# Two transformer blocks after a first one, run in token halves: attention of one half between the MLP of the other

## The edit

- After block 0, attention of one half (4 tiles) alternates with fc1 and fc2 of the other half in every engine's program (`attention_and_mlp`); between two such stretches come the norms and qkv that feed the next (`next_norms`). The rotation runs once per half (`rotate(k)`, called with the MLP of block 1). The MLP of block 0's first half runs inside the last steps of its attention; the MLP of the third block's second half runs alone at the end.
- Norms work on pairs of tiles. The normalised tile is written by ScalarE (`apply`), with mean times rstd prepared on GpSimd; before, VectorE wrote it. The modulation's first product is written back to PSUM.
- Block 0's loop is one step longer in its pipeline: values are weighed on GpSimd two steps after their scores and summed on VectorE three steps after. It takes more of the chain (`CH_L0`), and the exponential begins at step 3. Its sums and the wide operands of the exponential are read from PSUM banks where they came from SBUF.
- The weights of the rotation are loaded in eight pieces into buffers idle at the time, so the buffers for the products of queries and keys are free earlier; the generators run at steps 0 and 1 of the loop.
- Each PSUM bank has one role. fc2 has one bank (Y) where it had two, and waits for the gate product of the tile before; block 0's sums have one (S) where they had two.

```diff
...
+CH_L0 = ((2, 1, 2), (2, 1, 2), (2, 1, 2), (2, 2, 3), (2, 1, 2), (2, 1, 2), (2, 1, 2),
+         (1, 1, 2), (1, 1, 2), (1, 1, 2), (1, 1, 1), (0, 0, 1))
...
+EXPM_FIRST = {3: 0, 4: 2, 5: 4, 6: 6, 7: 8}
+EXPM_SECOND = {3: 1, 4: 3, 5: 5, 6: 7, 7: 9}
...
-        prod_slot = [prod_qk, hT_flat[:, 0:NP]]
-        prod_pv = [hT_flat[:, NP:2 * NP], kexp_flat[:, NP:2 * NP]]
...
+        prod_slot = [vexp_flat[:, VHALF:VHALF + NP], kexp_flat[:, 0:NP]]
+        prod_pv = [kexp_flat[:, NP:2 * NP], kexp_flat[:, 2 * NP:3 * NP]]
+        o_heads = kexp_flat[:, 3 * NP:3 * NP + 2 * D].rearrange("p (i f) -> p i f", i=2)
...
-        FC2_BANK = (6, 3)
-        QKV_FIRST = (T, T, HT)
...
-        O_BANK = (2, 3, 3)
...
+        F, Y, S, TQ, TK, O, CH = (0, 1), 2, 3, 4, 5, 6, 7
+        EX = (TQ, TK)
...
+            def generators(r):
+                if r == 0:
+                    pe.wait_ge(ld_rot, 16 * B * 2)
...
+                for kc in range(2):
+                    k = C + 1 - kc
+                    for q in range(B):
+                        mm = pe.matmul(ps[32 * q:32 * q + 32, F[r], :], sT[0:k, kc, :], rotw[r * B + q][0:k, kc, :],
+                                       start=kc == 0, stop=kc == 1)
+                mm.then_inc(v_ps, 1)
...
+            def sum_products(t, steps):
+
+                pe.wait_ge(qk_prod, t + 1)
+                if t == 0:
+                    pe.wait_ge(qkv_sb, T)
+                else:
+                    pe.wait_ge(sub_done, t)
...
+                        chain(share(steps, d, DH - 1))
+                mm.then_inc(s_ps, 1)
...
+            def fc2(n, t):
+                pe.wait_ge(gelu_done, 2 * MC * n + MC * (t // HT + 1))
...
+                    pe.wait_ge(gated2, T * n + t)
...
+                for m in range(MC):
+                    rows = P if m < MC - 1 else R + 1
+                    mm = pe.matmul(ps[:, Y, 0:D], hT[0:rows, m, t * P:(t + 1) * P],
+                                   w2[0:rows, n % 2, m, :], start=m == 0, stop=m == MC - 1)
+                mm.then_inc(m_ps, 1)
...
+            def rotate(h):
...
+            for st in range(L0_END):
+                ch = CH_L0[st]
+                if st in EXPM_FIRST:
+                    expm(EXPM_FIRST[st], ch[0])
+                else:
+                    chain(ch[0])
+                if 0 <= st - 4 < T - 1:
+                    o_transpose(0, st - 4)
...
+                else:
+                    chain(ch[1])
+                if 0 <= st - 4 < T - 1:
+                    project(0, st - 4)
+                if st == 0:
+                    generators(0)
+                if st == 1:
+                    generators(1)
                     modulation(2)
                     gates_by_sequence(2)
-
...
+                    ln2_transpose(0, 0)
+                if st == T + 1:
+                    ln2_transpose(0, 1)
+                    fc1(0, 0, 0)
+                    fc1(0, 0, 1)
+                if st == T + 2:
+                    fc1(0, 0, 2)
+                    fc1(0, 0, 3)
+                    fc1(0, 0, 4)
+                if st == T + 3:
+                    for t in range(HT):
+                        fc2(0, t)
+                if st in EXPM_SECOND:
+                    expm(EXPM_SECOND[st], ch[2])
+                else:
+                    chain(ch[2])
+            o_transpose(0, T - 1)
+            project(0, T - 1)
+            ln2_transpose(0, 2)
+            ln1_transpose(1, 0)
+            ln1_transpose(1, 1)
...
+            def attention_and_mlp(n, h, m, k):
...
+                qk_transpose(0)
+                fc1(m, k, 0)
+                qk_transpose(1)
+                fc1(m, k, 1)
+                scores(0)
+                fc1(m, k, 2)
+                scores(1)
+                probs_transpose(0)
+                fc1(m, k, 3)
+                scores(2)
+                probs_transpose(1)
+                values(0)
+                fc1(m, k, 4)
+                scores(3)
+                probs_transpose(2)
+                values(1)
+                o_transpose(n, t0)
+                fc2(m, u0)
+                probs_transpose(3)
+                project(n, t0)
+                values(2)
+                fc2(m, u0 + 1)
+                o_transpose(n, t0 + 1)
+                values(3)
+                project(n, t0 + 1)
+                fc2(m, u0 + 2)
+                o_transpose(n, t0 + 2)
+                fc2(m, u0 + 3)
+                project(n, t0 + 2)
+                o_transpose(n, t0 + 3)
+                project(n, t0 + 3)
+                if m == 1:
+                    rotate(k)
+
+            def next_norms(n1, h1, n2, h2):
+
+                ln2_transpose(n2, 2 * h2)
+                ln1_transpose(n1, 2 * h1)
+                ln1_transpose(n1, 2 * h1 + 1)
+                project_qkv(n1, HT * h1)
+                project_qkv(n1, HT * h1 + 1)
+                ln2_transpose(n2, 2 * h2 + 1)
+                project_qkv(n1, HT * h1 + 2)
+                project_qkv(n1, HT * h1 + 3)
+
+            attention_and_mlp(1, 0, 0, 1)
+            next_norms(1, 1, 1, 0)
+            attention_and_mlp(1, 1, 1, 0)
+            next_norms(2, 0, 1, 1)
+            attention_and_mlp(2, 0, 1, 1)
+            next_norms(2, 1, 2, 0)
+            attention_and_mlp(2, 1, 2, 0)
...
+            def skew():
+
+                v.wait_ge(ex_v, 1)
+                v.tensor_tensor(pair_banks(), pair_banks(),
+                                sgn[:].unsqueeze(1).to_broadcast([P, PAIRS, R]), ALU.mult).then_inc(a_ps, 1)
+                v.wait_ge(a_ready, 1)
+                for buf, c, i in ((pol, cf[7], 0), (EF[:, 0], cf[4], 1), (low, 1.0, 2)):
+                    ins = v.scalar_tensor_tensor(out=buf, in0=pair_banks(), scalar=c, in1=eye(i),
+                                                 op0=ALU.mult, op1=ALU.add)
+                ins.then_inc(ex_dve, 1)
...
+            def gate2(n, t):
+                v.wait_ge(m_ps, T * n + t + 1)
+                v.tensor_tensor(delta[:, t, :], ps[:, Y, 0:D], gates[:, n, t, 1, :],
+                                ALU.mult).then_inc(gated2, 1)
...
+            def weigh_heads(t):
+
+                prod = prod_pv[t % 2].rearrange("p (h d k) -> p h d k", h=HEADS, d=DH)
+                acc = ps[:, Y, 0:D].rearrange("p (h d) -> p h d", h=HEADS)
+                for i in range(2):
+                    v.wait_ge(pv_prod, 2 * t + i + 1)
+                    hs = slice(HC * i, HC * i + HC)
+                    ins = v.tensor_reduce(acc[:, hs], prod[:, hs], AX.X, ALU.add)
+                link(ins)
+                if t >= 2:
+                    v.wait_ge(o_stored, 16 * B * (t - 1))
+                v.tensor_tensor(o_heads[:, t % 2].rearrange("p (h d) -> p h d", h=HEADS), acc,
+                                rinv[:, t % 4, :].unsqueeze(2).to_broadcast([P, HEADS, DH]),
+                                ALU.mult).then_inc(heads_out, 1)
+
...
+            for st in range(L0_END):
+                ch = CH_L0[st]
+                chain(ch[0])
+                if st in EXPM_FIRST:
+                    expm(EXPM_FIRST[st])
+                if 1 <= st <= T:
+                    sum_probs(st - 1)
+                if st == T - 1:
+                    ln2_stats(0, 0)
+                chain(ch[1])
+                if st < T:
+                    shift_scores(0, st)
+                if 0 <= st - 4 < T - 1:
+                    gate1(0, st - 4)
+                if st == T:
+                    ln2_stats(0, 1)
+                if 0 <= st - 3 < T:
+                    weigh_heads(st - 3)
+                if st == 1:
                     modulation(2)
-                    chain(1)
-
+                if st == 2:
+                    skew()
+                if st == T:
+                    ln2_modulate(0, 0)
+                if st == T + 1:
+                    ln2_modulate(0, 1)
+                if st == T + 3:
+                    ln2_stats(0, 2)
+                    for t in range(HT):
+                        gate2(0, t)
+                chain(ch[2])
+                if st in EXPM_SECOND:
+                    expm(EXPM_SECOND[st])
...
+            def rotated(k):
+                for t in range(HT * k, HT * k + HT):
+                    v.wait_ge(d_ps, t + 1)
+                    v.tensor_tensor(x[:, t, :], x[:, t, :], ps[:, (Y, S)[t % 2], 0:D], ALU.add).then_inc(x_rot, 1)
+
+            def next_norms(n1, h1, n2, h2):
+                ln2_stats(n2, 2 * h2)
+                gate1(n2, HT * h2 + 3)
+                if n1 == 2:
+                    rotated(h1)
+                ln1_stats(n1, 2 * h1)
+                ln1_stats(n1, 2 * h1 + 1)
+                ln2_modulate(n2, 2 * h2)
+                ln2_stats(n2, 2 * h2 + 1)
+                ln1_modulate(n1, 2 * h1)
+                ln1_modulate(n1, 2 * h1 + 1)
+                ln2_modulate(n2, 2 * h2 + 1)
...
+            def apply(g, done):
+                for t in (2 * g, 2 * g + 1):
```

(148 more changed lines are left out.)

1326 lines of the change are left out of this document (612 added, 714 removed).

## The program it belongs to

```python
x = L0(x, c)      # norm, modulate, attention over the 16 HEADS of one token, proj, gate; norm, modulate, MLP 576, gelu, gate
x = L1(x, c)      # the same block, but attention over the 32 tokens of a sequence, with norms of q and k per head
x = L2(x, c)      # U = qr(P); R = expm(skew(silu(c) @ W.T + b)), 64x64 per sequence; x + (xU R - xU) U^T
x = L3(x, c)      # the block again, attention over tokens, tanh gelu
# shift, scale and gate of each block: silu(c) @ ada_w + ada_b
```

## The kernel as it stood

| | |
|---|---|
| time, median of 3 runs | 519.64 us (519.1 to 521.04) |
| profiled execution | 519.76 us, span 517.9 us |
| PE busy | 377.2 us (73%), 3153 matmuls |
| PEld busy | 254.4 us (49%) |
| DVE busy | 339.2 us (65%) |
| ACT busy | 118.8 us (23%) |
| POOL busy | 167.5 us (32%) |
| chain of waits that ended last | DVE 44%, PE 40%, issue 7%, ACT 4%, DMA 2%, POOL 2% |
| granted TensorE clock, mean | 0.825 |

### Profiler output for the unedited kernel

The page is one execution under the profiler, slowest core; times in us unless marked ns, Lnnn a source line. Parts: engine busy times, 40 slices in busy tenths (PEclk is TensorE's granted clock), DMA queues, the critical chain, the costliest instruction groups (busy, mean ns, idle before and its releaser), DMA issues.

```text
span 517.9 us, 8372 instructions
## 1 busy us (share of the span) xinstructions
PE 377.2 (73%) x3153; PEld 254.4 (49%) x3153; DVE 339.2 (65%) x1134; ACT 118.8 (23%) x198; POOL 167.5 (32%) x167
## 2 busy tenths in 40 slices
PE   3599963563748687646989786586799757887797
PEld 3345642452636566532358543354338533455337
DVE  6635189989989988656577857875753353665311
ACT  1021100200002022121200036863120304763130
POOL 3200754843829756105002237012002014052103
PEclk9997596967869887757985586699999958998699
DMA  9945760001001010200000300000000000000001
GB/s 234 191 103 124 149 135 2 6 7 11 8 7 13 6 13 9 19 6 2 1 0 2 85 0 1 0 3 1 1 1 1 0 0 2 1 4 1 0 1 46
DMA packets 28152, 15.50 MB, mean 30 GB/s; under 512 B 21856, under 2 KB 26544, under 8 KB 28032
## 3 DMA queue, kind: packets, MB, share of 16 engines
q1 hardware_dynamic: 28112, 14.97, 14.0%
HBM read 13.15 MB, written 1.81 MB: 29 GB/s over the span
## 4 chain that ended last, share of the span: by engine, by line
DVE 44%; PE 40%; issue 7%; ACT 4%; DMA 2%; POOL 2%; SPq 0%; DVEq 0%; POOLq 0%; ACTq 0%
PE ps L289 9%; PE ps L290 7%; PE ps L659 6%; PE ps L301 4%; PE ps L432 3%; DVE kexp L986 3%; DVE fcol L725 3%; PE ps L552 2%; DVE xn L850 2%; PE ps L523 2%; DVE ps L713 2%; DVE fcol L710 2%; DVE rowmax L953 2%; DVE piv L709 2%; DVE RD L743 2%
## 5 line engine op out<-in xcount | busy, mean ns | idle before, releaser
L1276 POOL TENSOR_TENSOR x<-x,delta 128x144 f32<-128x144 f32 x48 | 23.7, 495 | 154.8 <-DVE delta L1008 95.6
L301 PE MATMUL ps<-W,const 64*64 64x66 f32 x128 | 17.2, 268 | 48.7 <-DVE W L728 47.3
L289 PE MATMUL ps<-xmT,w 128*128 128x512 f32 (+1 forms) x60 | 35.5, 676 | 8.3 <-DVE xmT L865 8.3
L301 PEld LDWEIGHTS ps<-W,const 64*64 64x64 f32 x128 | 12.4, 166 | 59.3 <-DVE W L728 54.9
L659 PE MATMUL ps<-w,hT 128*128 128x144 f32 (+1 forms) x240 | 41.1, 339 | 0.0
L1206 ACT ACTIVATE probs<-probs 128x512 f32<-128x512 f32 (+1 forms) x24 | 13.5, 561 | 110.2 <-DVE probs L957 100.0
L659 PEld LDWEIGHTS ps<-w,hT 128*128 128x128 f32 (+1 forms) x240 | 38.0, 231 | 1.3 <-issue 0.8
L1339 POOL COPY vexp<-qkv 32x144 f32<-32x144 f32 x64 | 24.1, 377 | 44.2 <-ACT qkv L1157 40.5
L432 PE MATMUL ps<-const,xn 128*72 128x128 f32 x96 | 19.5, 372 | 23.2 <-DVE xn L850 19.5
L1315 POOL TENSOR_TENSOR kexp<-qkv 128x2304 f32<-128x2304 f32 x4 | 22.5, 5632 | 36.8 <-PE ps L365 36.8
L1157 ACT COPY qkv<-ps 128x432 f32<-128x432 f32 x24 | 12.2, 517 | 96.6 <-PE ps L290 96.6
(11 more groups left out here) (168 smaller groups left out, 898.9 us busy)
## 6 DMA issues: line engine op xcount, KB each, us to landing
gates<-gate_scratch SPq DMA_DIRECT2D x12, 288.0 KB, 5.6
kexp<-rot_w_dram SPq DMA_DIRECT2D x1, 2560.0 KB, 19.2
w<-fc_w_dram SPq DMA_DIRECT2D x6, 360.0 KB, 21.0
hT<-ada_w_dram SPq DMA_DIRECT2D x3, 540.0 KB, 7.0
wq<-qkv_w_dram SPq DMA_DIRECT2D x3, 270.0 KB, 4.5
x<-x_in_dram SPq DMA_DIRECT2D x1, 576.0 KB, 3.7
o_scratch<-kexp SPq DMA_DIRECT2D x32, 18.0 KB
o<-o_scratch SPq DMA_DIRECT2D x8, 72.0 KB, 1.9
```

What stands on the lines that cost most here:

```text
L289: pe.matmul(dst, lhs(0, k0), rhs(0, k0), start=True, stop=False)
L301: mm = pe.matmul(ps[0:R, 7, ROW2 * i:ROW2 * i + stop - k], ident[0:R, k + i:k + i + 1].to_broadcast([R, R]), src[:, k:stop], start=True, s ...
L1276: g.tensor_tensor(x[:, t, :], x[:, t, :], delta[:, t % 4, :], ALU.add).then_inc(done, 1)
```

## A guess before measuring

The prediction took VectorE to bound block 0's attention and TensorE to be nearest to a bound afterwards. Block 0 ending near 218 us plus 243 us for the rest gave about 461 us, range 430 to 498.

## On the chip

Change in run time: +9.7%.

The changed kernel took 572.65 us (median of 4 runs, 567.58 to 577.12) against 520.34 us: ratio 1.0973, 95% interval 1.0893 to 1.1054. The run of 577.12 us was in a slow state, and the ratio goes by the other three. It is slower by some 51 us, where 461 us was forecast.

What follows compares the result with a forecast made beforehand.

Steps and rivals of the forecast that it cites:

- block 0 with half of its MLP ends at 218 us: First regime, bound by VectorE: block 0 was to end near 218 us with half of its MLP inside.
- the rest takes 243 us: Second regime, after block 0: 243 us, with two serial rotations and a lone last half MLP inside.
- VectorE's work in block 0: Block 0: about 25 us of VectorE saved, 40 us of chain put into the loop, about 147 us in all.
- The wide steps of the exponential: Block 0: four steps of 6.4 us, reading PSUM instead of SBUF, each to save about 5 us of VectorE.
- The earlier start: First 70 us of the kernel: GpSimd's products start sooner, which should give back about 12 us.
- at its present share of busy time: Block 0: VectorE's about 147 us of work at its busy share before the change would take 160 us.
- TensorE busy 84% from there on: After block 0: MLP matmuls between attention steps raise TensorE's busy share from 78% to 84%, giving 243 us.
- the two rotations and the lone last half of an MLP: After block 0: serial stretches counted inside the 243 us, with no time of their own.
- The way to the other side: Whole kernel: fixed orders block one another, TensorE 70% busy for 291 us, block 0 ends near 232: 523 us; slower 0.09.

## Looking back

### Why the prediction was wrong

**The cause, outright.** The forecast was a sum of two terms: block 0 with half of its MLP ends at 218 us, and the rest takes 243 us. The profiled run of the changed kernel needed 274 us and 292 us, so both terms were too small, by 56 and by 49 us. Block 0's loop is held by two rings of waits (a ring is a chain of steps on several engines that comes back to its start), which taking work off VectorE does not shorten, and its pipeline is two steps deeper. In the rest, loads of ScalarE's activation tables and serial stretches, neither of which had a term of its own, leave TensorE idle.

Against the kernel before, the loss shows in one cut. Both kernels begin the second block's attention near 315 us. By then TensorE has been busy 218.4 us before and 187.7 us after: block 0 gave up work and gained no time by it. From there the kernel before needs 203 us and the changed one 251 us. These 48 us are the whole difference between the two profiled spans (517.9 and 565.8 us). After the cut TensorE is busy 25 us more, since half of block 0's MLP and half of the second block's qkv were put off to there, and idle 23 us more.

**Right: VectorE's work in block 0.** The forecast put it at 147 us; it is 149 us (131.6 + 17.6 from 48 to 276 us). The wide steps of the exponential fell from 6.4 to 1.22 us and the head products from 1.04 to 0.31 us by taking operands from PSUM. The Trainium skill, "SBUF — State Buffer", section "Who interferes with whom", says that a VectorE instruction with two SBUF inputs and a GpSimd instruction that reads SBUF contend for a port pair that one of them holds at a time. The trace agrees: three steps with both inputs in SBUF began 0.1 us after a GpSimd product of 5.4 us and took 6.4 us, and three of the same shape with GpSimd idle took 1.22 us. The earlier start came too: the first sums of scores begin at 48.6 us, 60.1 us before, and about 12 us was forecast.

**Wrong, the first and largest step: "at its present share of busy time".** The forecast divided those 147 us by VectorE's 92%, its busy share in the loop before, and so let block 0 end at 218 us. It ended at 274 us: VectorE was busy only 65% of the 228 us from 48 to 276. The 92% was no property of the loop. The slow instructions stood where VectorE would else have waited for TensorE's answer in the steps of the orthogonalisation. From the first sums on, the waits for these answers took 12.5 us before and 46 us after.

Two rings of waits hold the changed loop. The first is the orthogonalisation: the loop now holds 53 of its steps, where it held 35. Run behind the loop, each step alone took 2.52 us, 0.86 us of it waiting. Without the steps the loop fell only from 225 to 168 us, and a turn of it (one tile) from 19.5 to 17.0 us, because the second ring held it: head sums, the output o to HBM and back, its transpose, the next sums. The change sums the heads two steps of the loop later and transposes o one step later. So o's way through HBM, 8 us, has one step of slack where it had two, and TensorE's next sums wait behind it in order. Giving o its second step back left a turn at 19.3 us and brought about 4 us, not clear of the spread. With both, the orthogonalisation out of the loop and o given its second step, a turn took 12.0 us; the kernel took 624 us, where with the orthogonalisation out alone it took 655 us (one run each). Two rings ran side by side, and removing VectorE's work shortened neither: a turn took 18.2 us before the change.

Most of the growth of the loop lies at its front. From the first sums of scores to the first head sums it takes 71 us, 29 us before; from there to the last tile's head sums 140 us, 118 us before. The 42 us at the front are about two turns, and the sums of the heads come two steps later in the loop; the forecast had no term for that. With the orthogonalisation out of the loop the 71 us fell to 39. What the depth costs by itself no run shows.

**Wrong, the second step: TensorE busy 84% from there on.** Its work was forecast right, 204 us against 200.1 us from 274 us on, but it was busy 69% of 292 us. Two things had no term of their own.

The first is ScalarE. In the kernel before, gelu and the exponential stood in separate stages and their tables were loaded 6 times. In the four mixed parts, where attention of one half of the tokens alternates with the MLP of the other, they take turns, which makes it 35 loads of 1.283 us each. The Trainium skill, "ScalarE activation tables: per-element evaluation and per-set limits", section "What a function is on this engine", puts two functions of different sets one load of 1283 ns apart; the trace agrees. "ScalarE: Activation LUTs" of the Trainium skill, section "What ACT_TABLE_LOAD costs", counts 2.66 us for a switch with a drain; here gelu ended at 324.47 and the exponential began at 325.78, 1.31 us, and the measurement decides. With gelu replaced by Identity, everything else alike, the time fell by 18 us to 551.9 us, and the mixed parts from 34 to 37 us to 29 to 32 us, TensorE 95% busy in them. So the loads cost some 18 us, a third of the loss, and the kernel without them is still 6% slower than before. With all five gelus of a mixed part put together, 24 loads fewer, the time was 572.5 us: nothing won.

The second is what lies between the mixed parts. The forecast named the two rotations and the lone last half of an MLP, but gave them no time beyond the 84%. Attention of one half and MLP of the other end together, so both norms, the rotation and qkv follow with nothing independent beside them in the program's order. Before, from 315 us on, norms, qkv and rotation outside attention took 9 + 11 + 19 + 10 = 49 us; after, the three stretches between take 79 us and the last norm about 10 more. Part of that is work carried over; part is that each row of five engines now runs once per half. The rotation shows it: 11 us in one piece before (400.8 to 412.2 us), 10 and 12 us after (411.9 to 422.3 and 472.1 to 483.7 us). TensorE runs these stretches at a granted clock of 0.68 to 0.75, a mean of its two levels, 1.2 and 2.4 GHz, after idling: the qkv products of one tile took 3.0 us at first (from 356.0 us) and 1.45 us a few us later (from 362.8 us). With the fc1 products of two mixed parts moved ahead into that room the time was 564.5 us, 7 us less. How much of the loss a kernel without these stretches would save was not isolated by a run.

**What mixing itself brought.** The four mixed parts take 142 us. I estimate the same work apart at 146 us from the trace before: attention 40 + 41, MLP 37 + 36, less the 8 us that TensorE spent on qkv inside the second of these attention stages (the half MLP taken over at the front and the half left over at the end cancel). With Identity the parts take 122 us. By this estimate mixing is worth some 24 us, of which the table loads took 20.

**The way to the other side** was named (fixed orders that block one another: one fc2 bank, a rotation per half, norms in a row; TensorE 70%, 523 us), with a chance of 0.09 for any slower outcome. Its TensorE share was near the truth, 69%, and the rotation per half and the norms in a row are in the stretches above. The bank was not it (TensorE waited 5.1 us in all for a gate product), and its block 0, ending at 232 us by no sum that is shown, was still 42 us too early.

### What to carry to other kernels

A busy share near 90% of an engine in a ping-pong with another need not mean that its work is the bound; the work may only cover waits. Before dividing new work by that share, add up one turn of each dependence ring, and expect the ring to stay when the work goes. Before two stages are mixed, write down for every engine, the idle one too, what changes at each turn; a ScalarE busy 23% came to hold 21% of the chain of waits, a third of that table loads. Two halves that run in lock step reach their serial parts together, and a stage split in two can cost nearly twice as much (the rotation: 11 us before, 10 and 12 us after). Expect mixing to pay only where independent work is kept for those parts; no run here shows how much that would bring.

### What the runs showed of the hardware

Two runs changed where fc1 stands in the mixed parts: one moved it out of the second block's parts, the other grouped the gelus in all four and moved fc1's last two products forward. In the second block's parts the granted clock was then 0.70 to 0.81, where it had been 0.92 and 0.94; a run that left these parts as they were showed 0.95 and 0.92. With the gelus grouped, the same 308 matmuls of the first part kept TensorE busy 34.8 us instead of 31.0. In the third block the grouping lowered the clock of one part from 1.00 to 0.90, and the part kept its length (34.5 us, 34 before). The other stayed at 1.00 and became 2.5 us shorter (32.5 us, 35 before). So what is saved in waits can go back through the clock. Why it fell in some parts and not in the other these runs do not show.
